# A graph attention layer and a routed feed-forward: order of loads and gathers, statistics joined later, and logits with the gate weights held still

### Which function is being tuned?

```python
# x (6250, 256) f32; 100000 edges (src, dst), sorted by dst; H = 8 heads of C = 32
h = (layernorm(x) @ W).reshape(N, H, C)
a_src, a_dst = einsum('nhc,hc->nh', h, att_src), einsum('nhc,hc->nh', h, att_dst)
alpha = leaky_relu(a_src[src] + a_dst[dst], 0.2)
attn = exp(alpha - segment_max(alpha, dst)[dst]);  attn /= segment_sum(attn, dst)[dst]
out = segment_sum(h[src] * attn, dst).reshape(N, 256) + bias + layernorm(x)
x = x + layernorm(elu(out)) * ln_scale + ln_bias
# top-1 routing to 8 experts, capacity 977 tokens each, hidden width 1024
y = layernorm(x)
logits = y @ gate_w + gate_b;  idx, prb = argmax, max of softmax(logits)
# a token's place in its expert is its rank by index; ranks over capacity give 0
x = x + where(kept, (relu(y @ w1[idx] + b1[idx]) @ w2[idx] + b2[idx]) * prb, 0)
```

### Which lines change?

1. Stage 1: `x` comes in six loads instead of five; the second and third wait for the weights, and the last three and the tail stand between table stores. The edge counts and the sum matmul come later (tile 12 and 14).
2. GpSimd issues the first three windows' gathers at the end of block 1, once the table is stored, and starts stage 2 at window 3.
3. SyncE loads the edge lists of the first batches in equal portions.
4. The first half's statistics in stage 3 are joined 7 pairs later, and their scale at the end of the first pass.
5. The logits: the gate weights (128 x 8) are stationary and the turned tiles stream past, 256 columns at a time; ScalarE copies the 8 x 256 result, and TensorE turns it back to 128 x 8 for each tile.
6. All four fetches of the first half slot are issued in block 3 instead of two.

```diff
+        PRE = UN
+        def gather_tile(pool, w, j):
+            o = (w % RING * SUB + j) * ROW
+            pool.indirect_dma_start(Gf2[:, o:o + ROW], None, table,
+                                    bass.IndirectOffsetOnAxis(srcs[:, w * SUB + j:w * SUB + j + 1], 0)).then_inc(s_g[w % GS], 16)
...
-            starts = [0, 4, 14, 26, 38, NB]
+            starts = [0, 4, 10, 20, 30, 40, NB]
+            DEV = [2, 8, 16, 23, 31]
-            SUMT = 9
+            SUMT = 14
...
-                for i, (t0, t1) in enumerate(chunks):
-                    t1 = min(t1, NB - 1)
+                def load_x(i):
+                    t0, t1 = chunks[i][0], min(chunks[i][1], NB - 1)
                     sp.dma_start(x_sb[:, t0:t1, :], x[t0 * P:t1 * P, :].rearrange("(t p) d -> p t d", p=P)).then_inc(s_x[i], 16)
-                sp.wait_ge(s_tail0, 1)
-                sp.dma_start(x_sb[0:TAIL, NB - 1, :], x[(NB - 1) * P:N, :]).then_inc(s_x[XCH], 16)
+                load_x(0)
+                sp.wait_ge(s_w, 48)
+                load_x(1)
+                load_x(2)
                 for t in range(NB):
                     sp.wait_ge(s_hr, t + 1)
                     sp.dma_start(table[t * P:(t + 1) * P, :], hrow[:, t % 4, :]).then_inc(s_tab[t % 4], 16)
+                    if t in (2, 10, 18):
+                        load_x(3 + t // 8)
+                    if t == 18:
+                        sp.wait_ge(s_tail0, 1)
+                        sp.dma_start(x_sb[0:TAIL, NB - 1, :], x[(NB - 1) * P:N, :]).then_inc(s_x[XCH], 16)
...
+                for i in range(4):
+                    pool.wait_ge(s_tab[i], 16 * len(range(i, NB, 4)))
+                for w in range(PRE):
+                    for j in range(SUB):
+                        gather_tile(pool, w, j)
...
-                        if t == max(chunks[i][0] + 2, chunks[i][1] - 3):
+                        if t == DEV[i]:
                             deviation(i + 1)
...
-                        if t == 3:
+                        if t == 12:
                             edge_counts()
...
-                    last = min(NBATCH, 4 * g + 2 if UN * (g + 1) + AHEAD <= RING else g + LEAD + 1)
+                    last = min(NBATCH, 5 * g + 6 if UN * (g + 1) + AHEAD <= RING else g + LEAD + 1)
...
-                for w in range(NWIN):
+                for w in range(PRE, NWIN):
...
-        EARLY = MT // 2
+        EARLY = MT
...
+                def copy_lt(g):
+                    a, b = pair(g)
+                    act.wait_ge(w_l, g + 1)
+                    wait_for(act, w_b, g - 1)
+                    act.copy(lt[0:NX, g % 2, 0:(b - a) * P], bank[2 + g % 2][0:NX, 0:(b - a) * P]).then_inc(w_lt, 1)
+
                 for g in range(NG):
                     exp_o(g)
-                    if g == HG + 4:
-                        deviation(1)
+                deviation(1)
...
                     copy_xt(g)
+                    if g > 0:
+                        copy_lt(g - 1)
+                copy_lt(NG - 1)
...
                 def logits(g):
                     a, b = pair(g)
                     pe.wait_ge(w_tc, g + 1)
+                    wait_for(pe, w_lt, g - 1)
+                    turned = xt2[:, g % 2, 0:(b - a) * D].rearrange("p (t k c) -> p t k c", k=KD, c=P)
+                    for k in range(KD):
+                        mm = pe.matmul(bank[2 + g % 2][0:NX, 0:(b - a) * P], gw[:, k, :], turned[:, :, k, :],
+                                       start=(k == 0), stop=(k == KD - 1))
+                    mm.then_inc(w_l, 1)
+
+                def back(g):
+                    a, b = pair(g)
+                    pe.wait_ge(w_lt, g + 1)
                     for t in range(a, b):
-                        for k in range(KD):
-                            mm = pe.matmul(bank[4][:, t * NX:(t + 1) * NX], xt2[:, g % 2, (t - a) * D + k * P:(t - a) * D + (k + 1) * P],
-                                           gw[:, k, :], start=(k == 0), stop=(k == KD - 1))
-                    mm.then_inc(w_l, 1)
-
-                for g in range(NG + 1):
+                        mm = pe.transpose(bank[4][:, t * NX:(t + 1) * NX], lt[0:NX, g % 2, (t - a) * P:(t - a + 1) * P], ident[0:NX, 0:NX])
+                    mm.then_inc(w_b, 1)
+
+                for g in range(NG + 2):
                     if g < NG:
                         turn(g)
-                    if g > 0:
+                    if 0 < g <= NG:
                         logits(g - 1)
+                    if g > 1:
+                        back(g - 2)
...
-                    if g - 3 == HG:
+                    if g - 3 == HG + 7:
                         dve.wait_ge(r_st, HG)
                         join_stats(1, 0, 2 * HG)
-                    if g - 3 == HG + 5:
+                    if g - 3 == NG - 1:
                         join_scale(1, 0, 2 * HG)
...
-                dve.wait_ge(w_l, NG)
+                dve.wait_ge(w_b, NG)
...
-                sp.wait_ge(s_xe[0], 16 * (MT - EARLY))
+                sp.wait_ge(s_xe00, 16 * EARLY)
                 sp.dma_start(out, rows_d[0:N, 0:D]).then_inc(s_oc, 16)
```

More of the change, by code:

```diff
@@ L165, in build @@
         s_etab, s_tabs = sem("s_etab"), sem("s_tabs")
+        GS = 4
+        s_g = [sem(f"s_g{r}") for r in range(GS)]
+        Gf2 = G[:, :, :].rearrange("p a b -> p (a b)")
+        PRE = UN
+        assert PRE < GS
+        def gather_tile(pool, w, j):
+            o = (w % RING * SUB + j) * ROW
+            pool.indirect_dma_start(Gf2[:, o:o + ROW], None, table,
+                                    bass.IndirectOffsetOnAxis(srcs[:, w * SUB + j:w * SUB + j + 1], 0)).then_inc(s_g[w % GS], 16)
         s_const = sem("s_const")
@@ L570, in build @@
             a4 = sb2("a4", [P, NJ, HEADS])
-            GS = 4
-            s_g = [sem2(f"s_g{r}") for r in range(GS)]
             landed, freed = sem2("landed"), sem2("freed")
@@ L592, in build @@
             bOHb = [bOH[i][:, 0:NJ // 2 * P // 2].bitcast(BF16) for i in range(2)]
-            Gf2 = G[:, :, :].rearrange("p a b -> p (a b)")
             W = x_sb[:, AW:NB, :].rearrange("p t d -> p (t d)")[:, 0:NJ * ROW]
@@ L661, in _ @@
                     for j in range(SUB):
-                        o = (w % RING * SUB + j) * ROW
-                        pool.indirect_dma_start(Gf2[:, o:o + ROW], None, table,
-                                                bass.IndirectOffsetOnAxis(srcs[:, w * SUB + j:w * SUB + j + 1], 0)).then_inc(s_g[w % GS], 16)
+                        gather_tile(pool, w, j)
             @block.scalar
@@ L1112, in build @@
             xt2 = xf3[:, 8 * D:12 * D].rearrange("p (r d) -> p r d", r=2)
+            lt = xf3[:, 12 * D:14 * D].rearrange("p (r c) -> p r c", r=2)
             xl = Gf[:, 0:NB * D].rearrange("p (t d) -> p t d", d=D)
@@ L1160, in build @@
             q_g, q_xl, q_m, q_x1, q_st = (sem3("q_" + n) for n in "g xl m x1 st".split())
-            w_t, w_tc, w_l, p_cs = (sem3(n) for n in "w_t w_tc w_l p_cs".split())
+            w_t, w_tc, w_l, w_lt, w_b, p_cs = (sem3(n) for n in "w_t w_tc w_l w_lt w_b p_cs".split())
             s_ln = sem3("s_ln")
```

### What did one profiled run look like?

One profiled execution on the slowest core, in us unless ns is written; L12 is line 12 of the kernel. 1 busy time (PEld: TensorE's weight loads), 2 busy tenths in 40 slices (PEclk: granted clock), 3 DMA queues, 4 the chain that ended last, 5 costly groups with the idle time before them and its releaser, 6 DMA issues. The chain is left out here.

```text
span 1785.1 us, 43193 instructions
## 1 busy us (share of the span) xinstructions
PE 1425.7 (80%) x11513; PEld 1070.8 (60%) x11513; DVE 1276.9 (72%) x4193; ACT 968.9 (54%) x2680; POOL 933.3 (52%) x994
## 2 busy tenths in 40 slices
PE   5815878778777777887778877868559999999997
PEld 4614666666666666666666665528537666676665
DVE  6445898888888887998888987798725354453534
ACT  3565777777777767777767766326321322213121
POOL 0175777777777777777777774160023332323211
PEclk9957999989899998999898988985579999999999
DMA  6353444444444444444444442422245222203300
GB/s 214 109 148 86 110 109 108 108 108 108 107 110 108 108 108 110 108 109 109 108 108 108 109 109 67 145 91 93 55 134 164 73 71 82 82 30 87 79 0 7
DMA packets 134238, 177.86 MB, mean 100 GB/s; under 512 B 59637, under 2 KB 103392, under 8 KB 133980
## 3 DMA queue, kind: packets, MB, share of 16 engines
q0 software_dynamic: 44352, 120.54, 25.9%
q1 hardware_dynamic: 89180, 55.68, 10.7%
q10 hardware_dynamic: 576, 0.39, 0.1%
HBM read 156.46 MB, written 29.27 MB: 104 GB/s over the span
## 5 line engine op out<-in xcount | busy, mean ns | idle before, releaser
L663 POOL DMA_INDIRECT G<-table,srcs x784 | 757.3, 966 | 254.0 <-issue 196.7
L814 PE MATMUL bank<-x_sb,oh 128*128 128x264 f32 x1968 | 552.9, 430 | 17.6 <-DVE x_sb L1030 15.6
L814 PEld LDWEIGHTS bank<-x_sb,oh 128*128 128x128 f32 x1968 | 392.4, 210 | 106.5 <-issue 34.6
L1030 DVE TENSOR_TENSOR x_sb<-G,bank 128x1024 f32<-128x1024 f32 x246 | 291.9, 1214 | 7.2 <-ACT bank L693 3.7
L1658 ACT ACTIVATE G<-bank,b1s 128x465 f32<-128x465 f32 (+1 forms) x128 | 85.2, 667 | 327.3 <-PE bank L1619 321.5
L725 ACT ACTIVATE dist<-iota_n,drel 128x128 bf16<-128x128 f32 x820 | 248.9, 397 | 0.0
L1587 POOL DMA_INDIRECT out<-ohT,tabs x64 | 67.3, 1051 | 289.9 <-DVE ohT L1715 278.9
L772 PE MATMUL bank<-ident,scm 128*96 128x128 f32 x82 | 26.1, 319 | 151.7 <-ACT scm L687 125.7
L1053 DVE TENSOR_TENSOR acc<-acc,bank 128x264 f32 x246 | 104.9, 426 | 52.1 <-PE bank L814 32.7
L1677 DVE COPY oh<-bank 128x512 f32<-128x512 f32 x32 | 20.7, 686 | 163.7 <-PE bank L1609 163.7
L709 ACT COPY ohT<-bank 128x768 bf16<-128x768 bf16 x164 | 122.8, 802 | 0.9 <-PE bank L783 0.9
(11 more groups left out here) (265 smaller groups left out, 2456.7 us busy)
## 6 DMA issues: line engine op xcount, KB each, us to landing
G<-table,srcs POOLq DMA_INDIRECT x784
acc<-in_L_ffn_w SPq DMA_DIRECT2D x8, 1024.0 KB, 7.5
table<-hrow SPq DMA_DIRECT2D x49, 132.0 KB, 1.7
out<-rows_d SPq DMA_DIRECT2D x1, 6250.0 KB
rows_d<-acc SPq DMA_DIRECT2D x6, 1024.0 KB, 4.6
G<-in_x SPq DMA_DIRECT2D x3, 1664.0 KB, 16.9
w1f<-in_L_ffn_w SPq DMA_DIRECT2D x4, 1024.0 KB, 5.2
w2f<-in_L_ffn_w SPq DMA_DIRECT2D x4, 1024.0 KB, 7.9
```

The lines of the kernel that those rows point to most:

```text
L663: pool.indirect_dma_start(Gf2[:, o:o + ROW], None, table, bass.IndirectOffsetOnAxis(srcs[:, w * SUB + j:w * SUB + j + 1], 0)).then_inc(s_g ...
L814: mm = pe.matmul(bAG[(r + u) % 2][:, 0:ROW], oh[:, r % 2, j, :], W[:, j * ROW:(j + 1) * ROW], start=(s == 0), stop=(s == SUB - 1))
L1030: dve.tensor_tensor(W4[:, u * SUB:(u + 1) * SUB].rearrange("p s h g -> p (s h) g")[:, :, 0:HC], g, e.unsqueeze(2).to_broadcast([P, SUB * H ...
```

### How long did it take before?

| | |
|---|---|
| median of three | 1784.17 us (1783.4 to 1788.81) |
| profiled execution, its span | 1786.84 us, 1785.1 us |
| busy PE, DVE, ACT, POOL | 1425.7, 1276.9, 968.9, 933.3 us |
| stage 1: last table store issued at | 81.5 us |
| stage 1, 60 to 80 us | PE busy 20.00 of 20 us, clock 1.00; DVE 10.40 |
| L360, projection, 272 columns, four passes at clock 1.00 | 1.08 us |
| stage 1, ScalarE L326 waits for a table store | 4.1 us, once, up to 29.1 us |
| stage 2: L663, gathers | 784, busy 757.3 us, idle before 254.0 us |
| stage 2: L687, ScalarE, idle before on SyncE's signal | 114.0 us |
| stage 2, two batches at its end, start to start | 1100.05 and 1110.85 us |
| stage 3, 1160 to 1180 us | DVE busy 20.00, POOL busy 20.00 of 20 us |
| stage 3, 1220 to 1240 us | PE busy 20.00, DVE 16.79, ACT 12.71, clock 0.50 |
| stage 4: start of the chain that ended last | 1320.0 us, nearly all PE from there to 1764 us |

### What happened to the run time?

The kernel now needs 1.5% less time.

The changed kernel takes 1758.05 us (median of four, 1755.82 to 1760.36), the one before 1786.22 us (four runs, 1783.4 to 1788.81): a ratio of 0.985, 95% interval 0.983 to 0.987, some 28 us less. The profiled execution has a span of 1758.3 us against 1785.1 us.

A forecast was written before the change was run, and what follows sets the result against it. Stage 2 was taken as bound by GpSimd's gathers, the second pass by PE at clock 0.50. Terms 5 + 3 + 12 - 1.5 + 6 + 1, about 25 us, gave 1759 us, range 1746 to 1774.

The forecast's parts named there:

- the loads, gathers and edge lists of stages 1 and 2: Stages 1 and 2: 5 us won at the gathers' start and hole, and 3 us in stage 1.
- all behind them: Stage 3 and the fetches: 12 us from the join, minus 1.5 for the scale, 6 from the logits, 1 from fetches.
- the later join of the first half's statistics: Stage 3: the join's first instruction takes 13.8 us while GpSimd adds; seven pairs later GpSimd has nearly finished: 12 us won.
- the later scale: Stage 3: it delays the second pass by 1.5 us.
- The logits: Second pass of stage 3: the clock rises from 0.50, and DVE and ACT bind instead of PE: 6 us off.
- dense streams of 256 columns: Second pass: four passes of 256 columns a pair replace eight short matmuls, 1.0 us at full clock, 1.9 at half.
- A pair: Second pass: DVE and ACT, each near 2.1 us a pair, bind, against 2.4 us of PE before.
- the edge loads and the early gathers: Start of stage 2: an earlier gather start and a smaller 11.51 us hole, not all won: 5 us for both.
- The chain: Stage 2: engines enter after twelve gathers, near 101 us; 18 edge loads precede SyncE's first signal; window 4 may wait 9 us.
- The early start: Start of stage 2: the early gathers take 3 to 4 us off the gathers' start at 89.17 us.
- stage 1: Stage 1: loses its 4.1 us store wait and the slow clock, gets shorter waits at tiles 10 and 18: 3 us won.
- The fetches of the first half slot: Behind the second pass: the earlier fetches give 1 us.

### Why was the prediction right in its total and wrong in two of its steps?

The forecast was 1759 us and the measured time 1758.05 us. That the total came out so close is luck, because errors of both signs met. For the loads, gathers and edge lists of stages 1 and 2 the forecast had 8 us, and the runs that put them back one by one add up to nothing (10.7 us won, 7.2 and 3.2 us lost); for all behind them it had 17.5 us, and there 16.3, 10.8 and 2.7 us were won. Added up these are 30 us, against 28 us measured for the whole.

The main cause of the outcome is the later join of the first half's statistics, 16.3 of the 28 us. In the kernel before, an addition of 24 elements a partition by VectorE took 13.8 us, because it came, with both its inputs in SBUF, while GpSimd was adding in SBUF; in five traces it ended 0.05 to 0.07 us after GpSimd's last addition, wherever it started, and took 13.8, 14.7, 14.1, 8.1 or 0.8 us accordingly. With the join, its square root and its scale put back and nothing else, the changed kernel took 1774.4 us, 16.3 us more. The forecast had 12 us for it, on the right mechanism; mis-sized were the side effects. ScalarE loaded its function table twice in mid pass, 1.28 us each time, and its exponentials came late after the pause, and both are gone as well: the first pass fell from 71.6 to 55.7 us. That it is the two inputs in SBUF that make it wait rests on a contrast: VectorE's other work of that pass, with one operand in PSUM or with one input alone, ran at 1.85 us a pair right beside the same additions. No run moved one of the two inputs.

The Trainium skill, "SBUF — State Buffer", section "SBUF: two separate sides", says that VectorE instructions with two SBUF inputs and GpSimd's that read SBUF take one pair of ports in turn, as an exclusive lock held for a whole instruction. The traces agree in that the instruction is shut out; here the wait was for some twenty GpSimd instructions of 0.7 us one behind the other, not for one.

The forecast took off 1.5 us because the later scale would hold up the second pass. That step failed too: VectorE stood 0.7 us at the start of the pass, but the pass took 48.1 us with the later scale and 48.0 us with the old one.

The logits were forecast at 6 us and brought 10.8 us: with them alone put back the kernel took 1768.8 us. The forecast said that dense streams of 256 columns would raise the clock, and that held: with the old form, 8 columns behind each load of 128 x 128 weights, TensorE was busy 20.00 of 20 us and was granted 0.50, while with the new form it went from 0.50 to 1.00 within 10 us of the start of the pass. Two things were mis-sized. A pair was put near 2.1 us, from VectorE's busy share, which gives 2.0 us; but neighbouring instructions overlap by nearly 0.1 us in the records, and at full load a pair took 1.79 us. And ScalarE's last square root no longer stood behind late copies from TensorE: VectorE waited 1.6 us for it instead of 4.7 us.

The Trainium skill, "TensorE: Matmul & The Clock Gate", section "LDWEIGHTS (loading the stationary operand)", says that the time of a weight load goes by its columns and not by its rows. The traces agree in the direction: in the second pass of the changed kernel a load of 128 rows and 8 columns took 89 ns on average, one of 8 rows and 128 columns 135 ns, and one of 128 rows and 128 columns 150 ns, all three averages with the slow start of the pass in them.

For the edge loads and the early gathers the forecast had 5 us together. Measured one by one, the edge loads in portions won 10.7 us in the kernel before, and the early gathers lost 7.2 us in the changed one. The chain was as forecast: all engines meet behind the twelve early gathers, SyncE then issues 18 edge loads before its first signal, and the fifth window of gathers waits for that signal, 11.44 us in the trace where 9 us were forecast. The early start was as forecast too: over four traces the first gather came some 3 us before that of the kernel without early gathers. What was not said is that the early gathers are a loss by themselves: the wait that they bring about and 3.8 us at the meeting of the engines cost more than the 3 us. With them left out the changed kernel took 1750.9 us.

The step that failed outright is stage 1: forecast 3 us faster, measured about 3 us slower. The forecast saw the one wait of 4.1 us for a table store go, with the slow clock behind it, and short waits come, and took the sum for a gain. In the trace there are three waits of 2.4 to 4.3 us for stores and three of 2.0 to 3.0 us for `x`, and the slow clock comes later instead: 0.91 between 20 and 40 us before, 0.92 between 40 and 60 us now. With the old stage 1 put back the changed kernel took 1754.9 us against 1758.05 us; the two intervals just overlap, but the last table store, too, went out at 79.3 to 81.6 us in the three traces with the old loads and at 82.0 to 86.2 us in the five with the new ones. A load between two stores delayed the store behind it by more than the ring of four rows hid, and each load now also came so late that VectorE waited for it.

The fetches of the first half slot were put at 1 us and the stretch shrank by 2.7 us: before, TensorE turned the first half at 1314.0 us and then stood 4.97 us until the fetches issued behind the meeting had landed; now it turned both halves at once. This edit was not run by itself.

### What carries over to other kernels?

A tiny VectorE instruction with both inputs in SBUF waited here for the end of a whole run of GpSimd arithmetic: put it behind the run, or give VectorE work with an operand in PSUM meanwhile, and look for instructions whose mean is far above that of their shape. When two forms of a product cost TensorE a like time at one clock, choose the one that streams many columns past few weights; the clock may follow. Work that an engine issues ahead of a meeting of all engines is not early for those that must wait at it: count what they have to do behind it before the first result is needed.

### What was not expected of the hardware?

TensorE at 20.00 of 20 us busy, with weight loads busy as long, was granted 0.50 for 50 us on end when the logits between its turns had 8 columns, and 1.00 when they had 256, at 19.88 of 20 us busy with weight loads 9.81 us: a full busy row in the profile was no sign that the clock would rise.

VectorE was shut out for up to 14.7 us by GpSimd instructions of 0.7 us each; it was not let in between two of them.
